# One-hot rows in f32 from the start: f32 transposes, no widening pass on ScalarE, and two steps moved in the loop

## The diff under test

The one-hot rows are written as f32 by the comparison, into a ring of four. The bf16 copies of the identity and of the row of numbers are gone, as is ScalarE's pass that widened the rows; the transposes work on f32, and the segment sum reads the ring directly. The ring's slot is now free again when the segment sum of its quad is done. Within a step, VectorE makes the one-hot rows after the clip rather than ahead of the products, and TensorE transposes after the segment sum rather than ahead of it. A small buffer that lived in the dropped tile has one of its own.

```diff
-        onehot = sb("onehot", [P, 4, G * P], bf16)
-        onehot32 = sb("onehot32", [P, 2, G * P], f32)
+        onehot = sb("onehot", [P, 4, G * P], f32)
...
-        ident16 = sb("ident16", [P, P], bf16)
-        iota16 = sb("iota16", [P, P], bf16)
+        iota_f = sb("iota_f", [P, P], f32)
...
-            def expand(q, j, first2):
-
-                act.wait_ge(oh_ready, q + 1)
-                if not first2:
-                    act.wait_ge(seg_ready, q - 1)
-                act.activation(onehot32[:, j % 2, :], onehot[:, j % 4, :], ACT.Copy).then_inc(oh32_ready, 1)
...
-                act.activation(onehotT[:, j % 2, :], bank(j % 2)[:, 0:CH // 2].bitcast(bf16), ACT.Copy).then_inc(ohT_ready, 1)
+                act.activation(onehotT[:, j % 2, :], bank(j % 2), ACT.Copy).then_inc(ohT_ready, 1)
...
-                    if has(s):
-                        expand(s, j, first and j < 2)
...
-                    ins = pe.transpose(bank(j % 2)[:, t * P // 2:(t + 1) * P // 2].bitcast(bf16),
-                                       onehot[:, j % 4, t * P:(t + 1) * P], ident16[:, :])
+                    ins = pe.transpose(bank(j % 2)[:, t * P:(t + 1) * P],
+                                       onehot[:, j % 4, t * P:(t + 1) * P], ident[:, :])
...
-                pe.wait_ge(oh32_ready, q + 1)
...
-                    ins = pe.matmul(seg(j, t), onehot32[:, j % 2, t * P:(t + 1) * P], wgt[:, j % 2, t, :], start=True, stop=True)
+                    ins = pe.matmul(seg(j, t), onehot[:, j % 4, t * P:(t + 1) * P], wgt[:, j % 2, t, :], start=True, stop=True)
...
+                    if has(s - 1) and not (first and j == 0):
+                        segment_sum(s - 1, j + 3, first and j <= 2)
                     if has(s + 3):
                         transposes(s + 3, j + 3, False)
-                    if has(s - 1) and not (first and j == 0):
-                        segment_sum(s - 1, j + 3, first and j <= 2)
...
-                    dve.wait_ge(oh32_ready, q - 3)
+                    dve.wait_ge(seg_ready, q - 3)
                 oh = onehot[:, j % 4, :].rearrange("p (g n) -> p g n", g=G)
-                dve.tensor_tensor(oh, iota16[:, :].unsqueeze(1).to_broadcast([P, G, P]),
+                dve.tensor_tensor(oh, iota_f[:, :].unsqueeze(1).to_broadcast([P, G, P]),
...
-                    if has(s + 3):
-                        onehots(s + 3, j + 3, first and j == 0)
...
                         clip(s + 1, j + 1)
+                    if has(s + 3):
+                        onehots(s + 3, j + 3, first and j == 0)
                     add(2)
                     add(3)
```

More of the change, by code:

```diff
@@ L78, in build @@
         blk_pack = sb("blk_pack", [1, QUADS], i32)
+        blk_part = sb("blk_part", [1, QUADS], i32)
         kv = sb("kv", [P, 4, G, KV], f32)
@@ L106, in build @@
         kv_out_buf = wgt[:, :, :, :].rearrange("p a b c -> p (a b c)")[:, 0:2 * KV].rearrange("p (s c) -> p s c", s=2)
-        cnt = onehot32[:, 1, 0:NB + 1]
-        thr = onehot32[:, 1, P:P + NB + 1]
+        cnt = onehot[:, 1, 0:NB + 1]
+        thr = onehot[:, 1, P:P + NB + 1]
         cnt_i = prod[:, P:2 * P].bitcast(i32)
@@ L112, in build @@
             keys[:, SIDE - QUADS:SIDE].bitcast(i32),
-            onehot32[:, :, :].rearrange("p a b -> p (a b)").bitcast(i32),
+            blk_part[:, :],
             wgt[:, :, :, :].rearrange("p a b c -> p (a b c)").bitcast(i32))]
@@ L140, in build @@
         acc_zero = sem("acc_zero")
-        ring_ready, oh_ready, t_ready, ohT_ready, oh32_ready = (sem(n) for n in ("ring_ready", "onehot_ready", "transposed", "onehotT_ready", "onehot32_ready"))
+        ring_ready, oh_ready, t_ready, ohT_ready = (sem(n) for n in ("ring_ready", "onehot_ready", "transposed", "onehotT_ready"))
         q_ready, seg_ready, exp_ready = sem("q_gathered"), sem("seg_summed"), sem("exp_ready")
@@ L347, in _ @@
                                     pattern=[[-1, P]], channel_multiplier=1))
-            link(pool.tensor_copy(ident16[:, :], ident[:, :]))
             link(pool.iota(cnt_i[:, 0:P], [[2, P]], base=0, channel_multiplier=0))
-            link(pool.tensor_copy(iota16[:, :], cnt_i[:, 0:P]))
+            link(pool.tensor_copy(iota_f[:, :], cnt_i[:, 0:P]))
             link(pool.iota(cnt_i[:, 0:NB + 1], [[-P, NB + 1]], base=0, channel_multiplier=0))
@@ L1036 @@
 _INS = ["x", "src", "dst", "L0_gnn_qTrans", "L0_gnn_kTrans", "L0_gnn_vTrans", "L0_gnn_ln_scale", "L0_gnn_ln_bias"]
-POOL_CONSTS = 10
+POOL_CONSTS = 9
 def kernel(**inputs):
```

## What the kernel has to compute

```python
rows, cols = src, dst
q = (x[rows] @ wq).reshape(e, 8, 16)
k = (x[cols] @ wk).reshape(e, 8, 16)
v = (x[cols] @ wv).reshape(e, 8, 16)
att = exp(clip(sum(q * k, -1), -10, 10))             # (e, 8)
den = segment_sum(att, rows)                         # per source node
res = segment_sum(att / (den[rows] + 1e-8) * v, rows) + x
out = layernorm(x + layernorm(res) * scale + bias)
```

## The kernel as it stood

| | |
|---|---|
| time, median of 3 runs | 5176.15 us (5175.44 to 5176.48) |
| span of the profiled execution | 5176.7 us |
| busy: TensorE, VectorE, ScalarE, GpSimd | 58%, 73%, 32%, 65% |
| busy share of the 16 DMA engines in the loop, 2000 to 3000 us | 0.34 |
| GpSimd in the same stretch | 769.54 us busy, 757 indirect DMAs |
| VectorE in the same stretch | 685.95 us busy |
| TensorE in the same stretch | 649.67 us busy, mean granted clock 0.76 of full speed |
| largest shares of the chain that ended last | GpSimd's indirect DMA 24%, issue 24%, VectorE 23%, DMA 23% |

### Profiler output for the unedited kernel

How to read it: one execution, slowest core, us unless ns; L and a number is a source line. 1 busy time by engine, 2 the same in 40 slices (tenths; PEclk the granted TensorE clock), 3 DMA queues, 4 the chain that set the end, 5 groups by cost and what they waited for, 6 DMA issues and landing times.

```text
span 5176.7 us, 88866 instructions
## 1 busy us (share of the span) xinstructions
PE 2983.2 (58%) x17001; PEld 2661.1 (51%) x17002; DVE 3795.6 (73%) x8860; ACT 1637.7 (32%) x4136; POOL 3381.6 (65%) x3288
## 2 busy tenths in 40 slices
PE   0212546666666666666666666666666666666640
PEld 0212335555556655556555555555556565555540
DVE  9999986666666666666666666666666666666668
ACT  7785432222222222222222222222222222222225
POOL 0000027777777777777777777777777777777755
PEclk9556877777777777777777777777777777777755
DMA  0000223333333333333333333333333333333363
GB/s 34 0 0 22 85 68 100 100 99 99 100 99 99 99 100 98 99 99 100 99 100 99 99 99 99 100 99 101 100 101 99 99 99 98 99 100 99 99 68 85
DMA packets 208263, 458.72 MB, mean 89 GB/s; under 512 B 53994, under 2 KB 104678, under 8 KB 208102
## 3 DMA queue, kind: packets, MB, share of 16 engines
q0 software_dynamic: 154752, 422.78, 29.3%
q1 hardware_dynamic: 53478, 35.58, 2.3%
HBM read 438.90 MB, written 19.25 MB: 89 GB/s over the span
## 4 chain that ended last, share of the span: by engine, by line
POOL 24%; issue 24%; DVE 23%; DMA 23%; PE 3%; DVEq 2%; ACT 1%; POOLq 1%; SPq 0%; ACTq 0%
POOL kv L387 24%; DMA kv<-kv_rows,ring 22%; DVE keys L720 5%; DVE keys L721 4%; DVE acc L877 4%; DVE wgt L869 2%; PE psum L642 1%; DVE att L862 1%; DVE att L857 1%; PE psum L652 1%; DVE keys L966 1%; DVE keys L736 1%; DVE keys L737 1%; DVE keys L953 1%; PE psum L586 1%
## 5 line engine op out<-in xcount | busy, mean ns | idle before, releaser
L387 POOL DMA_INDIRECT kv<-kv_rows,ring x3224 | 3270.6, 1014 | 1250.3 <-issue 923.1
L642 PE MATMUL psum<-q_nodes,onehotT 128*128 x6448 | 1276.4, 359 | 1494.9 <-ACT onehotT L507 1490.6
L642 PEld LDWEIGHTS psum<-q_nodes,onehotT 128*128 128x128 f32 x6448 | 1079.1, 253 | 1685.1 <-issue 1685.1
L853 DVE TENSOR_TENSOR prod<-kv,psum 128x512 f32<-128x512 f32 x806 | 553.9, 687 | 1188.1 <-DMA kv<-kv_rows,ring 1131.7
L652 PE MATMUL psum<-wgt,onehot 128*128 128x136 f32 x6448 | 1328.8, 369 | 8.1 <-DVE wgt L869 8.1
L652 PEld LDWEIGHTS psum<-wgt,onehot 128*128 128x128 f32 x6448 | 1197.3, 269 | 9.0 <-DVE wgt L869 9.0
L501 ACT ACTIVATE wgt<-att 128x32 f32<-128x32 f32 x806 | 184.7, 229 | 3169.2 <-DVE att L862 2510.8
L877 DVE TENSOR_TENSOR acc<-acc,psum 128x136 f32 x3224 | 939.8, 291 | 124.7 <-PE psum L652 0.7
L869 DVE TENSOR_TENSOR wgt<-kv,wgt 128x512 f32<-128x512 f32 x806 | 557.5, 692 | 38.4 <-issue 35.1
L844 DVE TENSOR_TENSOR onehot<-iota,ring 128x512 bf16<-128x512 bf16 x806 | 550.8, 684 | 0.0
L857 DVE TENSOR_REDUCE att<-prod 128x32 f32<-128x512 f32 x806 | 546.9, 679 | 0.1
(11 more groups left out here) (101 smaller groups left out, 1015.7 us busy)
## 6 DMA issues: line engine op xcount, KB each, us to landing
kv<-kv_rows,ring POOLq DMA_INDIRECT x3224
kv_rows<-wgt SPq DMA_DIRECT2D x98, 128.0 KB, 1.7
kv<-in_x SPq DMA_DIRECT2D x26, 448.0 KB, 4.2
out<-keys SPq DMA_DIRECT2D x13, 448.0 KB, 3.3
acc<-in_src SPq DMA_DIRECT2D x1, 1562.5 KB, 6.9
acc<-in_dst SPq DMA_DIRECT2D x1, 781.5 KB, 9.9
acc<-in_dst SPq DMA_DIRECT2D x1, 781.0 KB, 8.4
kv<-in_x SPq DMA_DIRECT2D x2, 384.0 KB, 3.7
```

Source lines behind the costliest of these rows:

```text
L387: pool.indirect_dma_start(kv[:, j, t, :], None, kv_dram, bass.IndirectOffsetOnAxis(ap=ring[:, j, R_IDX, t:t + 1], axis=0)).then_inc(gather ...
L642: ins = pe.matmul(bank(2 + j % 2)[:, t * D:(t + 1) * D], onehotT[:, j % 2, t * P:(t + 1) * P], q_nodes[:, bass.ds(at[t], D)], start=True, ...
L853: dve.tensor_tensor(p, kv[:, j % 4, :, 0:D], ps, ALU.mult).then_inc(chain_v, 1)
```

## Expected

GpSimd's indirect DMAs were taken to bound the loop: 5176 us less 219 us from shorter ones gave 4957 us, and a few microseconds kept for remaining collisions made 4962 us, between 4935 and 5050 us.

## On the chip

New time over old: 1.092, so slower.

The changed kernel took 5651.95 us (median of 4 runs, 5636.96 to 5680.52) against 5176.31 us before in the same session: 1.092 times the time, 95% interval 1.0898 to 1.0943. The profiled execution spans 5678.1 us, 501 us more than before.

A forecast was written before the change was run, and what follows sets the result against it.

The forecast's parts named there:

- What bounds the kernel before: Main loop: GpSimd's indirect DMAs follow each other with 0.30 us of issue between; 757 took 769.54 us, filling 1000 us.
- the later comparison and the dropped pass would only fill or free idle time: VectorE's comparison placed after the clip and ScalarE's widening pass removed: neither was given any time in the sum.
- TensorE's idle time as room for the f32 transposes: TensorE, per quad: f32 transposes, if they double, add 0.54 us against 1.85 us of idle time.
- The gain of 219 us by a comparison in f32: GpSimd: with VectorE's comparison in f32, all 3224 indirect DMAs fall from 1.014 to the 0.946 us median, saving 219 us.
- The strongest way to the other side: f32 comparison after the clip blocks GpSimd every quad, losing 0.41 instead of 0.27 us: 5289 us; slower given 0.07.

## Looking back

### Why the prediction was wrong

The prediction was 4962 us and faster; the kernel took 5652 us.

**What bounds the kernel before: right.** GpSimd's indirect DMAs, 0.30 us apart, set the pace, and a shorter one is worth its length. When the changed kernel was freed of its ring by four more slots, 99% and more of its loop was again 3224 indirect DMAs of 0.986 us with 0.30 us between them.

**The main cause, and the step that failed: that the later comparison and the dropped pass would only fill or free idle time.** ScalarE's pass was also a buffer: it took the rows out of their slot one step ahead of the segment sum. Without it the slot is held until the segment sum of the same step, and the wait that the change puts in for this closes a ring: comparison on VectorE, transposes on TensorE, the move on ScalarE, then the q products and the segment sum on TensorE, which lets the next comparison start. It took 4.40 us a turn at full clock, 5.81 us on average from 2000 to 3000 us, where the mean granted clock was 0.73, against GpSimd's 5.29 us. The comparison stood 1304 us waiting for the segment sum. The changed kernel with eight slots instead of four, and loops unrolled to match, took 5080.8 us; with four slots and the segment sum ahead of the q products it took 5067.1 us. Either opens the ring, and either removes 571 us or more: the ring is the cause. The two places to see it beforehand were in the diff: the wait for the widening pass became a wait for the segment sum with the same distance of four, and the order had to be turned in two engines at once, which means that one wait now crosses both.

**TensorE's idle time as room for the f32 transposes: true of the kernel before, no argument for the one after.** The prediction set 0.54 us against 1.85 us of idle time per quad. With the old order and the pass kept, f32 transposes took 690 instead of 434 us and the time stayed (ratio 0.9996). Once TensorE stands in a ring, every part of it counts whatever its busy share, which is 61% in the changed kernel: when its clock fell from 1.00 to 0.50, its work for a quad grew from 2.74 to 5.00 us and the turn from 4.39 to 6.65 us. With eight slots, quads at the same place in the loop took 5.19 and 5.21 us.

**The gain of 219 us by a comparison in f32: wrong.** The prediction took only the bf16 comparison to lengthen indirect DMAs, and read from one row that the f32 weighting does not. That weighting had started 0.35 us into the indirect DMA. What counts is whether VectorE is inside such an operation as the indirect DMA begins: then it takes longer, in one row of the kernel before by 0.51 us, where the weighting ended 0.64 us after its start. In the kernel before, 23.1 of 52.9 us of lengthening in 960 us belong to the f32 weighting, and with an f32 comparison in the old order the mean stayed at 1015 ns (1014 before).

The Trainium skill states in "SBUF — State Buffer", section "Who interferes with whom", that a VectorE instruction with two inputs in SBUF contends with a GpSimd instruction that reads SBUF, and that one with at most one such input, outside the 2-port modes, does not. The trace agrees: the indirect DMA reads its row numbers from the ring in SBUF, and in 960 us of the kernel before 142 of 177 starts under the comparison or the weighting (two inputs in SBUF) were lengthened, and none of 324 under the q product, the accumulation or the reduction (one). Of the 35 others, in five the VectorE instruction was about to end, and in the rest it had begun less than 0.04 us ahead of the indirect DMA, or after its start.

**The strongest way to the other side: wrong in cause.** The prediction's case for a loss was 5289 us, with the later comparison meeting an indirect DMA in every quad. The loss came from the ring instead. The moves alone made the kernel before 2% faster (5077.9 us in one execution against 5183.3 us), because its indirect DMAs fell from 1014 to 984 ns, 99.5 us in sum. More of them were lengthened, 188 instead of 143 in 960 us, but by 0.14 us on average instead of 0.36; comparison and weighting no longer run back to back there, but that this is the reason is not shown.

### What to carry to other kernels

A copy that looks like pure cost may be what frees a buffer early: before removing it, write down which instruction then frees the slot, and follow that wait around the loop until it closes or reaches work of an earlier step. Add up the ring at the granted clock of the loop, not at full clock, with the loop's branch in it, and compare it with the period of the engine that sets the pace; idle time read before the change says nothing about a ring that the change makes. And read a collision from many rows sorted by where the operation stood when the other began, not from one pair of rows that overlap.

### What the runs showed of the hardware

- An indirect DMA on GpSimd of 0.946 us was lengthened where a VectorE comparison or weighting had begun ahead of it and still ran 0.13 us after its start, by what was then left of that operation (to within 0.02 us, 142 starts). One that began after the indirect DMA did not lengthen it (0.94 to 0.95 us). In the kernel with eight slots, every one of 117 starts under the comparison or the weighting alone was lengthened.
- One-hot rows cost VectorE the same in either type: 0.684 us in bf16 and 0.683 us in f32 for 128x512, in the old order.
- The same 20 TensorE instructions of a quad took 2.74 us at a granted clock of 1.00 and 5.00 us at 0.50. In the 7.42 us turn at 0.66, the clock's record falls from 1.00 to 0.50 at 2021.05 us, while TensorE sat idle for 2.00 us at the head of its loop.
